# Attention's output weights loaded whole, its bias table on ScalarE, and a sum moved behind the norm

## What was changed

The output weights get a buffer of their own (`wo32`, 16 chunks of 256 columns) and one load, issued behind the partial sums and the value weights. ScalarE writes the bias table, between the copy of the first Gram matrix and the norm, and splits all the output weights between the transposes of the normalised rows and the second root. VectorE's remainders of them stay where they were. Pair 2 is summed where pairs 2 and 3 were; the six choices of pair 3 are added one by one ahead of the first six fp16 remainders of queries and keys, and its statistics ahead of the seventh. ScalarE waits for the sums before it writes queries and keys, whose place the partial sums hold.

```diff
--- before.py
+++ after.py
@@ -228,8 +228,7 @@
 
         qT = take(QC, 2, TB * P // 2).bitcast(F16)
         kT = take(KVH, 2, TB * P // 2).bitcast(F16)
-        wo32 = take(4, TB * P // 2)
-        q_low = wo32.bitcast(F16)
+        q_low = take(4, TB * P // 2).bitcast(F16)
         vx = take(TB, KVH, HD + 1)
         scores = take(2, 2, 2 * P)
         prob = take(2, 2, 2 * P)
@@ -244,6 +243,7 @@
         a_rstd = take(NT)
         a_ss = take(TB, 2)
         a_r = take(TB, 2)
+        wo32 = take(QC, DIM)
 
 
         s_x = [sem("s_x0"), sem("s_x1")]
@@ -408,6 +408,8 @@
 
                 sp.wait_ge(s_gram_mm, 1)
                 sp.dma_start(wv[:, :, :], wv_in).then_inc(s_wv, 16)
+                sp.wait_ge(a["wlo"], 3)
+                sp.dma_start(wo32, wo_in).then_inc(s_wo, 16)
 
         @block.sync
         def _(sp):
@@ -433,14 +435,6 @@
                         else:
                             dst, src = qT[other, i - KC, half], q_low[mine, i % 4]
                         sp.dma_start(dst, src).then_inc(a_moved[i % 4], 16)
-                if b == 0:
-
-                    for i in range(4):
-                        sp.wait_ge(a_moved[i], 8 * (KC + QC))
-                    for i in range(4):
-                        if i:
-                            sp.wait_ge(a["wolo"], i)
-                        sp.dma_start(wo32, wo_in[:, 4 * i:4 * i + 4, :]).then_inc(s_wo, 16)
 
             sp.wait_ge(a["res"], NT)
             moe_sync(sp, moe[1])
@@ -568,11 +562,6 @@
                                 base=WINDOW - P, pattern=[[1, 2 * P]], channel_multiplier=-1))
             moe_gpsimd(g, moe[0])
 
-            g.wait_ge(moe[0].x, NT)
-            for h in range(HEADS):
-                ins = g.tensor_scalar(nbias[:, h, :], dist[:, :], float(ALIBI_RATIO ** h), None,
-                                      ALU.mult)
-            ins.then_inc(a["bias"], 1)
             moe_gpsimd(g, moe[1])
 
 
@@ -1038,6 +1027,13 @@
                     "p (k n) -> p k n", k=KD)).then_inc(s_gram, 1)
 
             gram_out(0)
+            act.wait_ge(a["wlo"], 3)
+            act.wait_ge(moe[0].ysh, NT)
+            act.wait_ge(moe[0].tab, 32)
+            for h in range(HEADS):
+                e = nc.scalar.activation(nbias[:, h, :], dist[:, :], ACT.Copy,
+                                         scale=float(ALIBI_RATIO ** h))
+            e.then_inc(a["bias"], 1)
             for b in range(BATCHES):
                 act.wait_ge(a["var"], 2 * b + 1)
                 nc.scalar.activation(a_rstd[:, TB * b:TB * (b + 1)], a_rstd[:, TB * b:TB * (b + 1)],
@@ -1052,6 +1048,12 @@
                         "p (g d) -> p g d", g=KVH)).then_inc(a["pj_act"], 1)
 
                 for i in range(12):
+                    if i == TB and b == 0:
+                        act.wait_ge(s_wo, 16)
+                        for j in range(4):
+                            part = slice(4 * j, 4 * j + 4)
+                            nc.scalar.activation(wo[:, 0, part, :], wo32[:, part, :], ACT.Copy,
+                                                 scale=W_SCALE).then_inc(a["wohi"], 1)
                     if i == TB:
                         act.wait_ge(a["var"], 2 * b + 2)
                         nc.scalar.activation(a_r[:, :, :], a_r[:, :, :], ACT.Sqrt
@@ -1068,6 +1070,7 @@
                                        ).then_inc(a["xhi"], 1)
                     if i == TB + 3:
                         values_out(0)
+                act.wait_ge(moe[0].x, NT)
                 for i in range(KC + QC):
                     act.wait_ge(a["pj"], 24 * b + i + 3)
                     for half in range(2):
@@ -1110,11 +1113,6 @@
                             ).then_inc(a["pt_act"], 1)
                     if n + 2 < PAIRS:
                         exps(n + 2)
-                    if b == 0 and n < 16 and n % 4 == 3:
-
-                        act.wait_ge(s_wo, 16 * (n // 4 + 1))
-                        nc.scalar.activation(wo[:, 0, n - 3:n + 1, :], wo32, ACT.Copy,
-                                             scale=W_SCALE).then_inc(a["wohi"], 1)
                     if n > 16 and n % 16 in TURN_AT:
                         turned(n // 16 - 1, TURN_AT.index(n % 16))
                 for i in range(4):
@@ -1381,25 +1379,29 @@
                 for pair in range(NT // 2):
                     combine(v, m, pair)
 
+        def combine_choice(v, m, pair, k):
+            for j, t in enumerate((2 * pair, 2 * pair + 1)):
+                if k == 0:
+                    v.wait_ge(m.part_ld[pair], 32 * m.c + 32)
+                    v.wait_ge(m.ysh, NT)
+                else:
+                    v.wait_ge(m.acc, 10 * pair + 2 * (k - 1) + j + 1)
+                v.scalar_tensor_tensor(out=x_res[:, t, :], in0=part[:, t, k, :],
+                                       scalar=w_tok[:, t, k:k + 1], in1=x_res[:, t, :],
+                                       op0=ALU.mult, op1=ALU.add
+                                       ).then_inc(m.x if k == TOPK - 1 else m.acc, 1)
+
+        def combined_stats(v, m, pair):
+            for t in (2 * pair, 2 * pair + 1):
+                v.wait_ge(m.x, t + 1)
+                ins = v.bn_stats(x_stats[:, t, :], x_res[:, t, :])
+            return ins
+
         def combine(v, m, pair):
-
-            tiles = (2 * pair, 2 * pair + 1)
             for k in range(TOPK):
-                for j, t in enumerate(tiles):
-                    if k == 0:
-                        v.wait_ge(m.part_ld[pair], 32 * m.c + 32)
-                        v.wait_ge(m.ysh, NT)
-                    else:
-                        v.wait_ge(m.acc, 10 * pair + 2 * (k - 1) + j + 1)
-                    v.scalar_tensor_tensor(out=x_res[:, t, :], in0=part[:, t, k, :],
-                                           scalar=w_tok[:, t, k:k + 1], in1=x_res[:, t, :],
-                                           op0=ALU.mult, op1=ALU.add
-                                           ).then_inc(m.x if k == TOPK - 1 else m.acc, 1)
+                combine_choice(v, m, pair, k)
             if m.c == 0:
-                for t in tiles:
-                    v.wait_ge(m.x, t + 1)
-                    ins = v.bn_stats(x_stats[:, t, :], x_res[:, t, :])
-                return ins
+                return combined_stats(v, m, pair)
 
         def attention_vector(v):
             U, PJ, SC, PT, O, X = bank[4:6], bank[0:4], bank[0:2], bank[2:4], bank[4:6], bank[6:8]
@@ -1426,10 +1428,7 @@
                     normalise(0)
                     v.wait_ge(a["wlo"], 3)
                     v.memset(vx[:, :, :, HD:HD + 1], 1.0).then_inc(a["ones"], 1)
-
-                    for pair in range(NT // 4, NT // 2):
-                        ins = combine(v, moe[0], pair)
-                    link(ins)
+                    link(combine(v, moe[0], NT // 4))
                 else:
                     normalise(1)
                 for t in range(TB):
@@ -1462,6 +1461,10 @@
                 for i in range(2 * TB):
 
                     dst, t = (xqT, xkT)[i % 2], i // 2
+                    if b == 0 and i < TOPK:
+                        combine_choice(v, moe[0], NT // 2 - 1, i)
+                    if b == 0 and i == TOPK:
+                        link(combined_stats(v, moe[0], NT // 2 - 1))
                     v.wait_ge(a["xhi"], 2 * TB * b + i + 1)
                     v.tensor_tensor(dst[:, 1, :, t * P:(t + 1) * P],
                                     (X + U)[i % 4][:, 0:DIM].rearrange("p (k n) -> p k n", k=KD),
@@ -1526,7 +1529,7 @@
                     if b == 0 and n < 16 and n % 4 == 3:
 
                         v.wait_ge(a["wohi"], n // 4 + 1)
-                        v.scalar_tensor_tensor(out=wo[:, 1, n - 3:n + 1, :], in0=wo32,
+                        v.scalar_tensor_tensor(out=wo[:, 1, n - 3:n + 1, :], in0=wo32[:, n - 3:n + 1, :],
                                                scalar=W_SCALE, in1=wo[:, 0, n - 3:n + 1, :],
                                                op0=ALU.mult, op1=ALU.subtract
                                                ).then_inc(a["wolo"], 1)
```

## The computation

```python
x = x + 0.5 * ffn(layernorm(x))        # 1024 tokens x 256, 64 experts, top 6, plus shared experts
x = x + attention(layernorm(x))        # the part that the change touches
x = x + 0.5 * ffn(layernorm(x))

def attention(x):                      # 2 batches of 512 tokens, 32 heads of 64, 8 key/value heads
    xq, xk, xv = rms_norm(x @ wq.T) * qn, rms_norm(x @ wk.T) * kn, x @ wv.T
    bias = slope[head] * dist          # window of 128 tokens behind, else -inf
    out = softmax(xq @ xk.T / 8 + bias) @ xv
    return out @ wo.T
```

## Baseline

| What | Value |
|---|---|
| Timed runs, median (lowest to highest) | 966.49 us (964.78 to 966.94) |
| Profiled execution, and its span | 961.41 us, 959.5 us |
| Busy in the span: PE, DVE, ACT, POOL | 88%, 71%, 53%, 37% |
| DVE, two norm statistics of a pair (L1401, at 305.46) | 0.74 us |
| DVE, scalings L1451 and L1454, mean: batch 1, batch 2 | 498 and 529 ns, 349 and 348 ns |
| POOL, the bias table L573, 305.63 to 334.43 | 32 passes |
| ACT, four passes of 1024 columns, L1116 | 4.2 us |
| ACT, passes L1028 of 2048 and of 1024 columns, mean | 1901 ns, 1044 ns |
| ACT, idle ahead of the norm's root, L1043 | 16.92 us |
| SyncE, load of the query rows, 2048 KB, to landing | 16.9 us |
| DMA rate, 278.5 to 295.4 us (five slices) | 348 to 367 GB/s |

### Its profile

One profiled execution on the slowest core, in us unless ns is written; L12 is line 12 of the kernel. 1 busy time (PEld: TensorE's weight loads), 2 busy tenths in 40 slices (PEclk: granted clock), 3 DMA queues, 4 the chain that ended last, 5 costly groups with the idle time before them and its releaser, 6 DMA issues.

```text
span 959.5 us, 16681 instructions
## 1 busy us (share of the span) xinstructions
PE 846.8 (88%) x5250; PEld 591.3 (62%) x5250; DVE 685.5 (71%) x1840; ACT 503.7 (53%) x1143; POOL 356.3 (37%) x376
## 2 busy tenths in 40 slices
PE   5898999999795888999989899999888899999950
PEld 4554665666472347899964399999655455556530
DVE  4976777776668886777647986776696677777637
ACT  3364665665320686665535875664525455656510
POOL 3446777777512800000000000000143677777720
PEclk9997999999997997999999999999989799999975
DMA  7704899896663242000002400000520489888738
GB/s 235 284 1 136 294 312 307 296 311 234 216 191 116 58 96 68 1 1 2 1 1 46 86 2 2 2 2 2 189 86 1 143 302 305 295 304 298 236 127 267
DMA packets 54388, 140.48 MB, mean 146 GB/s; under 512 B 8928, under 2 KB 31072, under 8 KB 54048
## 3 DMA queue, kind: packets, MB, share of 16 engines
q1 hardware_dynamic: 41632, 104.82, 34.1%
q0 software_dynamic: 12672, 34.62, 10.4%
HBM read 112.40 MB, written 20.71 MB: 139 GB/s over the span
## 4 chain that ended last, share of the span: by engine, by line
PE 53%; DVE 14%; DMA 11%; ACT 9%; issue 8%; POOL 4%; SPq 0%; DVEq 0%; ACTq 0%; POOLq 0%
PE bank L849 9%; PE bank L697 8%; DMA arena<-in_wr 7%; PE bank L629 5%; PE bank L836 5%; PE bank L823 5%; PE bank L876 4%; PE bank L628 4%; DVE x_res L1394 4%; PE bank L622 4%; ACT arena L1079 3%; DMA arena<-table_x,arena 2%; DVE arena L1484 2%; PE bank L686 2%; ACT arena L944 2%
## 5 line engine op out<-in xcount | busy, mean ns | idle before, releaser
L489 POOL TENSOR_TENSOR hid<-arena 128x176 f32<-128x176 f32 x30 | 33.3, 1122 | 378.8 <-ACT arena L939 378.8
L461 POOL DMA_INDIRECT arena<-table_x,arena x132 | 139.2, 1055 | 58.0 <-issue 27.1
L467 POOL DMA_INDIRECT parts<-arena x132 | 134.7, 1020 | 68.9 <-issue 28.0
L1090 ACT ACTIVATE arena<-arena 128x256 f32<-128x256 f32 (+1 forms) x256 | 109.1, 474 | 93.5 <-DVE arena L1498 91.8
L697 PE MATMUL bank<-arena 128*128 128x352 f16 x792 | 143.0, 318 | 10.2 <-DVE arena L1258 8.1
L1258 DVE SCALAR_TENSOR_TENSOR arena<-arena 128x704 f16<-128x704 f32 x132 | 117.9, 895 | 33.8 <-ACT arena L944 33.6
L1498 DVE CUSTOM_DVE_ANT_0 arena<-arena,bank 128x256 f32<-128x256 f32 (+1 forms) x256 | 88.3, 382 | 55.4 <-PE bank L823 54.8
L944 ACT ACTIVATE arena<-arena 128x704 f16<-128x704 f32 x132 | 104.6, 794 | 33.3 <-DMA arena<-in_wr 31.3
L849 PE MATMUL bank<-arena 128*128 128x65 f32 x896 | 119.5, 274 | 0.7 <-ACT arena L1108 0.5
L629 PE MATMUL bank<-arena 48*128 48x256 f32 x328 | 115.7, 433 | 0.0
L849 PEld LDWEIGHTS bank<-arena 128*128 128x128 f32 x896 | 113.6, 197 | 2.7 <-ACT arena L1108 1.1
(11 more groups left out here) (191 smaller groups left out, 1391.6 us busy)
## 6 DMA issues: line engine op xcount, KB each, us to landing
arena<-in_wm SPq DMA_DIRECT2D x60, 960.0 KB, 5.1
arena<-parts SPq DMA_DIRECT2D x16, 768.0 KB, 10.2
arena<-in_wr SPq DMA_DIRECT2D x60, 96.0 KB, 7.5
arena<-in_wm SPq DMA_DIRECT2D x12, 480.0 KB, 3.4
arena<-arena SPq DMA_DIRECT2D x64, 64.0 KB, 1.9
arena<-table_x,arena POOLq DMA_INDIRECT x132, 5.0
parts<-arena POOLq DMA_INDIRECT x132, 5.6
rows_or_wo<-in_wqn SPq DMA_DIRECT2D x1, 2048.0 KB, 16.9
```

The lines of the kernel that those rows point to most:

```text
L461: g.indirect_dma_start(out=blk[:, slot], out_offset=None, in_=table_x[c], in_offset=bass.IndirectOffsetOnAxis(ap=index.bitcast(U32), axis= ...
L467: g.indirect_dma_start(out=parts[c], out_offset=bass.IndirectOffsetOnAxis(ap=index.bitcast(U32), axis=0), in_=y_sb[:, r], in_offset=None). ...
L1090: e = nc.scalar.activation(prob[:, n % 2, hh, c0:2 * P], scores[:, n % 2, hh, c0:2 * P], ACT.Exp, bias=low[:, n % 2, hh:hh + 1], scale=-1.0)
```

## A guess before measuring

The prediction took the kernel to be bound by chains between engines where the change acts; 8.1 us in the first tile of scores plus 0.7 us at the start of attention made 8.8 us, so 957.7 us, range 954.8 to 960.8.

## On the chip

| | Before | After |
|---|---|---|
| Timed, median (lowest to highest) | 966.32 us (964.78 to 966.94, 4 runs) | 956.31 us (949.27 to 956.52, 4 runs) |
| Profiled execution, and its span | 961.41 us, 959.5 us | 956.48 us, 954.4 us |

The account below looks back on a forecast made before the run.

Parts of the forecast that it names:

- The tile's gain: First tile of scores, batch 1: 13.0 us over batch 2, of which VectorE's 4.9 us of remainders stay; 8.1 us saved.
- The moved sums: Start of attention: 5.1 us saved before the Gram products, 5.6 us back between fp16 remainders; step ends 0.5 us later.
- The bias table: Start of attention: without GpSimd writing it, VectorE's eight scalings take 0.35 us, not 0.50 and 0.53; about 1.2 us saved.
- ScalarE's room: Table, 13 us, fits ScalarE's 16.9 us idle before the norm; weight conversions, 4.2 us, the 16.27 us before the second root.
- The danger named, a late load: Weights landing at 312.5 instead of near 302 delay the second root to 316.7; with half the tile's gain, 970 us.
- 0.7 forecast: Start of attention, net of the moved sums (0.5 us later) and the bias table (about 1.2 us saved): 0.7 us saved.

## Looking back

### Why the time came out as forecast, and which steps did not

The main cause of the gain is the place of ScalarE's four splits of the output weights. In the first tile of scores, VectorE waited 6.3 us for them before its remainders. The forecast was 957.7 us, the changed kernel took 956.31 us. With the load and the splits alone moved ahead of the second root, that tile fell from 34.00 to 26.82 us and the kernel from 965.11 to 956.22 us: in the timed medians that is the whole gain. With the splits alone put back into the tile, fed from the same early load, the 6.3 us of waiting came back, the tile took 35.13 us and the kernel 963.63 us. The forecast had named this wait. It didn't name what went with it: TensorE's granted clock over the tile was 0.80 before, 0.78 with the splits put back, 0.87 with the load and the splits alone moved and 0.93 after the change. The tile's gain holds both, and no run parts them.

**The tile's gain, 8.1 us forecast, 7.8 us measured: the size was right by errors that cancel, which is luck.** The forecast compared the tile with that of batch 2, which converts nothing, and found 13.0 us of difference. It had taken batch 2's values one step too early, ahead of the first transposes of the attention's output (the turned heads) instead of behind them; counted to the same step, batch 2 takes 23.10 us, and the difference is 10.9 us. It then let VectorE's 4.9 us of remainders stay at full price. With the remainders left out, the tile fell from 26.20 to 24.42 us: they cost 1.8 us, and the rest runs in time in which VectorE would have waited, as its idle time grew from 3.31 to 5.76 us without them. Another 1.3 us is left to batch 2's 23.10 us. It goes with TensorE's clock, 0.62 for 4 us near the tile's start, where batch 2 had 1.00; that the clock alone makes it wasn't tested. So the tile's gain is 10.9 - 1.8 - 1.3 = 7.8 us.

**The moved sums, forecast to lose 0.5 us: they gain 1.0 to 1.9 us.** The failed step is that they come back at full price and TensorE's clock stays as it was. The Gram products start 5.4 us earlier (5.1 us forecast), and then take 3.67 us, against 5.33 to 6.31 us in the four profiles where TensorE stands idle for 5 to 6 us ahead of them. The sums, 5.6 us of work, do come back between the fp16 remainders, but from the second root to the first key projection the kernel takes only 4.0 us longer, with VectorE's scalings at 0.35 us. What the forecast put at nothing is a price behind that: TensorE, waiting up to 3.26 us for the remainders, ran at a mean clock of 0.64 in the 6 us around the start of the key projections, and from there to the last remainder of keys and queries the kernel took 1.9 us longer. With products added that keep TensorE busy, the clock was 1.00 and the 1.9 us were gone. Against the changed kernel with these sums alone put back, the change is -7.96 us from the first sum to the second root, +4.22 us from there to the first key projection and +1.89 us from there to the last remainder: 1.9 us in all. Up to 0.9 us of it is that the Gram products took 6.22 us in that run, and 5.33 us before the change.

**The bias table, forecast to save 1.2 us.** Moved alone, it made VectorE's eight scalings as fast as forecast, 0.35 us, but the time from the second root to the first key projection only 0.2 us shorter, because VectorE then waited 0.85 and 0.29 us for ScalarE's casts. The failed step is that VectorE sets the end of that stretch; without the moved sums in it, the casts did once the scalings were fast. With the sums in it VectorE has no idle time, so the fast scalings count there. Whether the table had to leave GpSimd for that wasn't tried: in the old code GpSimd begins it only when all sums are done, which is now behind the scalings.

On the slow scalings, the Trainium skill's page "SBUF — State Buffer", section "Who interferes with whom", says that VectorE and GpSimd share a pair of ports, held for a whole instruction, and counts `tensor_scalar` among the operations that can take it. The traces agree that VectorE is slower beside GpSimd: its scalings took 0.50 and 0.53 us beside GpSimd's passes, 0.35 us without, and two of them 1.11 us in the run in which four memsets of GpSimd ran beside them. How long the ports are held, no run here shows.

**ScalarE's room.** The forecast let the table take 13 us and the splits 4.2 us in idle time; they took 9.91 and 3.90 us, and both were hidden. The Trainium skill's page "ScalarE: Activation LUTs", section "What ACT_TABLE_LOAD costs", gives 186 ns plus 0.833 ns a column for such a pass and an overlap of about 93 ns with the next, an estimate of 306 ns for 256 columns; 9.91 us for 32 passes is 310 ns each, so the trace agrees.

**The danger named, a late load, came within a microsecond.** The 2 MB landed 12.1 us after their issue, at 306.40 us. That is 19.9 us behind the first sum, and the forecast's 302 us were 20.1 us behind the first sum of the kernel before. ScalarE's splits ended at 310.30 us and the root ran at 311.06 us.

From the first sum to the end of that tile the change gives 8.9 us (8.8 us forecast), 7.8 in the tile and 1.1 ahead of it (8.1 and 0.7 forecast). The mechanism of the tile was foreseen; that the sizes fit is luck, in both parts. The timed 10.0 us has an interval of 7.0 to 16 us by its ratio, so the rest needs no cause of its own.

### What to carry to other kernels

When a conversion is handed from one engine to another inside a tight loop, look at the second engine's idle time ahead of it: that wait is the price, and here it left only when the first engine's pass left the loop, however early its data were loaded. When two batches are compared in a chain of waits, count to the same step from an instruction that marks it in both, as the first turned heads here; one step was 2.16 us. When work is moved, look for the engine that now waits at the new place: here TensorE waited there, its clock fell, and 1.9 us of what the earlier Gram products had won was lost.

### What the runs showed of the hardware

TensorE's granted clock followed small waits. In the changed kernel its mean was 0.64 (part of the time at 1.2 instead of 2.4 GHz) in 318 to 324 us, behind waits of 0.62 to 3.26 us for VectorE, and the first 24 key products took 7.55 us. Where added products kept TensorE busy through these 6 us, the clock was 1.00 and the same 24 took 5.34 us. The same Gram products took 5.33 to 6.31 us behind a wait of 5 to 6 us, and 3.67 us behind one of 0.84 us. Over the first tile of scores the clock was 0.80 while VectorE waited for the splits, and 0.87 to 0.93 without that wait.

Four memsets of GpSimd, 3.94 us in all, put where VectorE scales, lengthened two of eight scalings from 0.35 to 1.11 us and a third to 0.52 us: beside another engine's work a short instruction can triple.

The kernel before, unchanged, ran from 959.0 to 970.96 us over 24 executions. In the two profiles compared here the end of the first mixture of experts alone differed by 4.58 us, half of what the change is worth.
